# Three mixture-of-experts layers run on gathered token-expert pairs, with the weights of a tile addressed by registers

### What is the reference?

```python
# layer 1 (softmax, top 2 of 7, hidden 352)
out = shared_out                                   # _expert(x, sg, su, sd)
scores, idx = top_k(softmax(x @ wr.T + rb), 2)
scores = scores / scores.sum(axis=-1, keepdims=True)
w = sum(scores[..., None] * one_hot(idx, 7), axis=-2)
for e in range(7):
    out = out + w[..., e:e + 1] * _expert(x, rg[e], ru[e], rd[e])
...
# layer 2 (top 2 of 8, hidden 256): the same with shared = silu(x @ Sg) * (x @ Su) @ Sd
...
# layer 3 (top 1 of 4, hidden 512, no shared expert, no weight)
expert_idx = argmax(h @ router_w, axis=-1)
for e in range(4):
    gate_raw, value = split(h @ expert_wv[e], 2, axis=-1)
    y = gate_raw * sigmoid(gate_raw) * value @ expert_proj[e]
    out = out + where((expert_idx == e)[..., None], y, 0.0)
```

### Which lines change?

The three expert phases are replaced by a routed phase; the shared experts stay as they were. The router is computed to its end first. From it VectorE and TensorE work out, for each chosen pair of token and expert, a row in a list sorted by expert, in which every expert begins on a multiple of 128 rows. GpSimd writes the tokens' rows (128 values, the pair's number and its weight) to that list in HBM by indirect DMAs of 128 rows each: 32, 32 and 16 in the three layers. The list is then read back in tiles of 128 rows that belong to one expert each. There are always 38, 39 and 19 tiles, the most that padding can need. A tile is turned, multiplied by gate and up weights (the weights are now the moving operand, 704, 512 and 1024 columns), activated, turned again in 128-wide pieces (3, 2, 4), multiplied by the down weights, weighted, and scattered by one more indirect DMA to its pairs' places in a second HBM array. At the end these answers are read back in order and added to `x`. Which expert's weights a tile takes is the value of a TensorE register; all of a layer's registers are loaded ahead of its first tile. The lists are filled with blank rows by three DMAs during an earlier phase. The next layer's normalization is a phase of its own again.

```diff
@@ -31,6 +32,9 @@
 L1F_EXPERTS, L1F_HID = 7, 352
 L2F_EXPERTS, L2F_HID = 8, 256
 L3F_EXPERTS, L3F_HID = 4, 512
+ROW = C + 2
+ID, SHARE = C, C + 1
+RING = 8
...
+class Dispatch:
+
+    def __init__(self, ph, m, router, experts, keep, bias, softmax, eps, stride):
...
+    def rank_dve(self, dve, m, st):
+        E, p, rank = self.E, self.p, m.rank[:, :, 0:self.E]
+        dve.wait_ge(self.scored, 1)
...
+        other = p.unsqueeze(2).broadcast_to([P, TILES, E, E])
+        dve.tensor_tensor(self.more, other, each(p, E), ALU.is_gt)
+        st.done(dve.tensor_tensor(self.same, other, each(p, E), ALU.is_equal))
+        st.done(dve.tensor_tensor(self.same, self.same, before, ALU.mult))
+        st.done(dve.tensor_tensor(self.more, self.more, self.same, ALU.add))
+        st.done(dve.tensor_reduce(rank, self.more, AX_X, ALU.add))
+        dve.tensor_scalar(m.member[:, 0:TILES, :], rank, self.keep - 0.5, None, ALU.is_lt).then_inc(self.enrolled, 1)
+        for k in range(self.keep):
+            last = dve.tensor_scalar(m.chosen[:, k], rank, float(k), None, ALU.is_equal)
+        st.done(last)
...
+    def place_dve(self, dve, m, st):
+        E = self.E
+        dve.wait_ge(self.counted, 1)
+        st.done(dve.tensor_tensor(m.filled[:, :, :], each(self.earlier[:, TILES], TILES), row(m.k["full"], E), ALU.is_gt))
+        st.done(dve.tensor_reduce(m.tiles_of[:, :], m.filled[:, :, :], AX_X, ALU.add))
+        before = m.k["before"].rearrange("p (e f) -> p e f", f=8)[:, 0:E, 0:E]
+        st.done(dve.tensor_tensor(m.first_parts[:, :, :], row(m.tiles_of[:, :], E), before, ALU.mult))
+        st.done(dve.tensor_reduce(m.first[:, :], m.first_parts[:, :, :], AX_X, ALU.add))
+        place = self.same.rearrange("p t e f -> p (t e f)")[:, 0:TILES * E].rearrange("p (t e) -> p t e", e=E)
+        st.done(dve.scalar_tensor_tensor(out=place, in0=row(m.first[:, :], TILES), scalar=float(P),
+                                         in1=self.earlier[:, 0:TILES], op0=ALU.mult, op1=ALU.add))
+        st.done(dve.tensor_tensor(m.part[:, :, :, :], m.chosen[:, :, :, :],
+                                  place.unsqueeze(1).broadcast_to([P, self.keep, TILES, E]), ALU.mult))
+        dve.tensor_reduce(m.share[:, :, :], m.part[:, :, :, :], AX_X, ALU.add).then_inc(self.steps, 1)
+        st.n += 1
+        dve.wait_ge(self.steps, st.n)
+        dve.tensor_copy(m.slot[:, :, :], m.share[:, :, :]).then_inc(self.placed, 1)
+
+    def list_dve(self, dve, m, st, tiles):
+        E = self.E
+        st.done(dve.tensor_tensor(m.last[:, :], m.first[0:1, :], m.tiles_of[0:1, :], ALU.add))
+        st.done(dve.tensor_tensor(m.passed[:, :, :], m.last[:, :].unsqueeze(1).broadcast_to([1, tiles, E]),
+                                  m.k["order"][0:1, 0:tiles].unsqueeze(2).broadcast_to([1, tiles, E]), ALU.is_le))
+        st.done(dve.tensor_reduce(m.owner[:, :], m.passed[:, :, :], AX_X, ALU.add))
+        dve.tensor_scalar(m.table[:, :], m.owner[:, :], E - 1.0, float(self.stride), ALU.min,
+                          ALU.mult).then_inc(self.listed, 1)
...
+class Mail:
+
+    def __init__(self, nc, name, experts, keep):
+        self.experts, self.keep, self.tiles = experts, keep, most_tiles(experts, keep)
+        self.sent = nc.dram_tensor(f"{name}_sent", (self.tiles * P, ROW), F32, kind="Internal").ap()
+        self.answer = nc.dram_tensor(f"{name}_answer", (keep * TOK + self.tiles * P, C), F32, kind="Internal").ap()
...
+def routed_phase(nc, m, name, mail, w, src, hidden, bias=None, softmax=True, eps=None, shared=False, residual=None, fetch=None):
+
+    E, K, J = mail.experts, mail.keep, mail.tiles
...
+    units = [(g, i) for g in range(GROUPS) for i in range(N)] if shared else []
+    U = len(units)
+
+    def weights(r, at, n):
+        return w["experts"][:, at:(E - 1) * stride + at + n][:, ds(r, n)]
...
+        @ph.block.sync
+        def _(sp):
+            if fetch is not None:
+                sp.dma_start(*fetch).then_inc(fetched, 16)
+            sp.wait_ge(sent, 16 * K * TILES)
+            for j in range(J):
+                if j >= RING:
+                    sp.wait_ge(left[j % RING], 16 * (j // RING))
+                sp.dma_start(m.arrived[:, j % RING, :], mail.sent[j * P:(j + 1) * P, :]).then_inc(arrived[j % RING], 16)
+            for n in range(RING):
+                sp.wait_ge(left[n], 16 * ((J - n + RING - 1) // RING))
+            for g in range(GROUPS):
+                for k in range(K):
+                    at = k * TOK + g * GROUP
+                    sp.dma_start(m.back[:, k, g * GT:(g + 1) * GT, :],
+                                 mail.answer[at:at + GROUP, :].rearrange("(t p) c -> p t c", p=P)).then_inc(returned[g], 16)
+            if fetch is not None:
+                sp.wait_ge(fetched, 16)
+
+        @ph.block.gpsimd
+        def _(pool):
+            pool.tensor_copy(m.staged[:, :, :, ID].bitcast(I32),
+                             m.k["home"][:, 0:K * TILES].rearrange("p (k t) -> p k t", k=K)).then_inc(homed, 1)
+            pool.wait_ge(homed, 1)
+            pool.wait_ge(copied, K)
+            pool.wait_ge(route.placed, 1)
+            for k in range(K):
+                for t in range(TILES):
+                    pool.indirect_dma_start(
+                        out=mail.sent[:, :], out_offset=bass.IndirectOffsetOnAxis(ap=m.slot[:, k, t:t + 1], axis=0),
+                        in_=m.staged[:, k, t, :], in_offset=None).then_inc(sent, 16)
+            for j in range(J):
+                pool.wait_ge(answered, j + 1)
+                pool.indirect_dma_start(
+                    out=mail.answer[:, :],
+                    out_offset=bass.IndirectOffsetOnAxis(ap=m.arrived[:, j % RING, ID:SHARE].bitcast(I32), axis=0),
+                    in_=m.leaving[:, j % RING, :], in_offset=None).then_inc(left[j % RING], 16)
+
+        @ph.block.tensor
...
+            def turn(j):
+                pe.wait_ge(arrived[j % RING], 16 * (j // RING + 1))
+                if j >= 1:
+                    pe.wait_ge(taken, j)
+                pe.transpose(m.pO[:, 0:P], m.arrived[:, j % RING, 0:C],
+                             m.k["ident"]).then_inc(turned, 1)
+
+            def grow(j, r):
+                pe.wait_ge(taken, j + 1)
+                if j >= 2:
+                    pe.wait_ge(crossed, j - 1)
+                tokens = m.tokT[:, j % 2, :]
+                if together:
+                    pe.matmul(prod[:, j % 2, 0:2 * hidden], tokens, weights(r, 0, 2 * hidden), start=True,
+                              stop=True).then_inc(grown, 1)
+                else:
+                    pe.matmul(gate_bank(j), tokens, weights(r, 0, hidden), start=True, stop=True)
+                    pe.matmul(up_bank(j), tokens, weights(r, hidden, hidden), start=True, stop=True).then_inc(grown, 1)
+
+            def flip(j):
+                pe.wait_ge(crossed, j + 1)
+                if j >= 2:
+                    pe.wait_ge(hidden_taken, j - 1)
+                for i in range(N):
+                    last = pe.transpose(m.pT[:, j % 2, i * P:(i + 1) * P], m.hid[:, j % 2, lap[i]:lap[i] + P], m.k["ident"])
+                last.then_inc(flipped, 1)
+
+            def shrink(j, r):
+                pe.wait_ge(hidden_taken, j + 1)
+                if j >= 1:
+                    pe.wait_ge(answered, j)
+                for i in range(N):
+                    last = pe.matmul(m.pG[:, 0:C], m.hidT[:, j % 2, i * P:(i + 1) * P],
+                                     weights(r, 2 * hidden + i * C, C), start=i == 0, stop=i == N - 1)
+                last.then_inc(shrunk, 1)
+
+            route.score_pe(pe, m)
+            route.count_pe(pe, m)
+            for u in range(U):
+                expand(u)
+                if u > 0:
+                    contract(u - 1)
+            if shared:
+                contract(U - 1)
+                pe.wait_ge(combined, GROUPS)
+            pe.wait_ge(route.listed, 1)
+            owner = {j: pe.value_load(m.table[0:1, j:j + 1], min_val=0, max_val=(E - 1) * stride) for j in range(J)}
+            for j in range(-1, J + 2):
+                if j + 1 < J:
+                    turn(j + 1)
+                if 0 <= j < J:
+                    grow(j, owner[j])
+                if 0 <= j - 1 < J:
+                    flip(j - 1)
+                if 0 <= j - 2:
+                    shrink(j - 2, owner.pop(j - 2))
+
...
+            for j in range(J + 1):
+                if j < J:
+                    act.wait_ge(grown, j + 1)
+                    act.activation(m.fired[:, j % 2, 0:hidden], gate_bank(j), ACT.Silu).then_inc(fired, 1)
+                if j >= 1:
+                    act.wait_ge(flipped, j)
+                    act.activation(m.hidT[:, (j - 1) % 2, 0:N * P], m.pT[:, (j - 1) % 2, 0:N * P],
+                                   ACT.Copy).then_inc(hidden_taken, 1)
+
...
+            def take(j):
+                dve.wait_ge(turned, j + 1)
+                dve.tensor_copy(m.tokT[:, j % 2, :], m.pO[:, 0:P]).then_inc(taken, 1)
+
```

(173 more changed lines are left out.)

222 lines of the change are left out of this document (145 added, 77 removed).

### What did one profiled run look like?

How to read it: one execution, slowest core, us unless ns; L and a number is a source line. 1 busy time by engine, 2 the same in 40 slices (tenths; PEclk the granted TensorE clock), 3 DMA queues, 4 the chain that set the end, 5 groups by cost and what they waited for, 6 DMA issues and landing times. The chain is left out here.

```text
span 2918.0 us, 43741 instructions
## 1 busy us (share of the span) xinstructions
PE 2365.1 (81%) x15615; PEld 1451.1 (50%) x15616; DVE 1608.4 (55%) x3761; ACT 1263.6 (43%) x2872; POOL 921.0 (32%) x907
## 2 busy tenths in 40 slices
PE   3973677767765887999669799789999998399798
PEld 1432355435631223666447666456666665255565
DVE  5766664476456775434555454545555554666433
ACT  1652465346623675222124322256666665135221
POOL 2312773177302330000000000057767776054000
PEclk9986899889976998999879799989999999689799
DMA  5620000000005230000010000010000000042000
GB/s 140 79 24 6 1 1 1 0 1 1 1 1 113 41 48 1 15 1 1 1 49 1 7 24 1 8 56 1 1 1 1 1 1 1 11 48 33 1 1 15
DMA packets 49828, 54.05 MB, mean 19 GB/s; under 512 B 9264, under 2 KB 47920, under 8 KB 48720
## 3 DMA queue, kind: packets, MB, share of 16 engines
q1 hardware_dynamic: 42992, 41.68, 8.3%
q0 software_dynamic: 4896, 8.81, 0.9%
q10 hardware_dynamic: 1728, 0.79, 0.2%
HBM read 24.25 MB, written 1.05 MB: 9 GB/s over the span
## 5 line engine op out<-in xcount | busy, mean ns | idle before, releaser
L2067 POOL TENSOR_SCALAR L3x_prob<-L3x_prob,L3x_inverse 128x512 f32<-128x512 f32 x256 | 395.5, 1562 | 182.6 <-DVE L3x_inverse L2245 182.6
L1224 DVE TENSOR_TENSOR W_probT<-W_prob,W_pS 128x512 f32<-128x512 f32 (+1 forms) x232 | 159.3, 687 | 341.7 <-ACT W_prob L1196 339.6
L1196 ACT ACTIVATE W_prob<-W_pS 128x512 f32<-128x512 f32 (+1 forms) x232 | 138.4, 596 | 463.1 <-PE W_pS L1159 463.0
L1168 PEld LDWEIGHTS W_pT<-fw,W_probT 128*128 128x128 f32 (+1 forms) x1856 | 242.9, 191 | 115.9 <-issue 105.1
L1168 PE MATMUL W_pT<-fw,W_probT 128*128 128x128 f32 (+1 forms) x1856 | 245.5, 275 | 3.1 <-DVE W_probT L1224 3.1
L2207 DVE CUSTOM_DVE_ANT_0 L3x_prob<-L3x_pS,L3x_mask_now 128x512 f32<-128x512 f32 x256 | 166.0, 686 | 147.4 <-PE L3x_pS L2075 147.4
L1158 PE MATMUL W_pS<-hT,fw 128*128 128x512 f32 (+1 forms) x464 | 240.8, 601 | 0.0
L1159 PE MATMUL W_pS<-hT,fw 128*128 128x512 f32 (+1 forms) x464 | 239.3, 597 | 0.0
L2152 ACT ACTIVATE L3x_prob<-L3x_prob,L3x_row_top 128x512 f32<-128x512 f32 x256 | 183.2, 716 | 73.0 <-DVE L3x_row_top L2207 73.0
L871 DVE TENSOR_REDUCE L1x_row_top<-L1x_pS 128x2 f32<-128x1024 f32 x128 | 155.2, 1223 | 63.0 <-PE L1x_pS L686 62.4
L815 ACT ACTIVATE L1x_prob_by_key<-L1x_pX 128x512 f32<-128x512 f32 x256 | 146.2, 597 | 91.0 <-PE L1x_pX L693 87.5
(11 more groups left out here) (380 smaller groups left out, 5056.5 us busy)
## 6 DMA issues: line engine op xcount, KB each, us to landing
L0x_key_stack<-xw SPq DMA_DIRECT2D x48, 128.0 KB
L1x_key_stack<-xw SPq DMA_DIRECT2D x96, 64.0 KB
L3f_stacks<-L3f_qk_part SPq DMA_DIRECT2D x96, 64.0 KB
fw<-in_f_L3f SPq DMA_DIRECT2D x1, 4483.5 KB, 14.1
fw<-in_f_L1f POOLq DMA_DIRECT2D x1, 4359.0 KB, 15.2
fw<-in_f_L0f POOLq DMA_DIRECT2D x1, 3890.0 KB, 14.7
fw<-in_f_L2f SPq DMA_DIRECT2D x1, 3460.0 KB, 12.0
L0x_query_stack<-xw SPq DMA_DIRECT2D x42, 64.0 KB
```

Of the source, the lines that this page charges most:

```text
L1168: last = pe.matmul(m.pT[:, order % 2, t * C:(t + 1) * C], hidden[0:size, k % 2, t * P:(t + 1) * P], down(i), start=i == 0 and t == 0, stop ...
L1196: act.activation(gated[0:size, k % 2, 0:GROUP], prod[0:size, k % 2, :], func, bias=bias).then_inc(activated, 1)
L1224: ins = dve.tensor_tensor(out, gate, up, ALU.mult)
L2067: pool.tensor_scalar(prob(u, h, t), prob(u, h, t), m.inverse[:, u % 2, h, t:t + 1], None, ALU.mult).then_inc(a.normed, 1)
```

### How long did it take before?

| | us |
|---|---|
| time, median of 3 runs (lowest to highest) | 2914.54 (2911.52 to 2919.23) |
| profiled execution, span | 2918.0 |
| TensorE (PE) busy | 2365.1, 81% |
| VectorE (DVE) busy | 1608.4, 55% |
| ScalarE (ACT) busy | 1263.6, 43% |
| GpSimd (POOL) busy | 921.0, 32% |
| layer 1's expert phase, about 1168 to 1435 in the span | PE busy 259.3 of the first 261 |
| layer 3's expert phase, about 2738 to 2912 | PE busy 171.4 of 174 |

### Did it help?

New time over old: 0.934, so faster.

The changed kernel takes 2724.4 us (median of 4 runs, 2722.7 to 2728.6) against 2916.6 us (4 runs, 2911.5 to 2919.2): a ratio of 0.934, 95% interval 0.932 to 0.936, or 192 us less.

The account below looks back on a forecast made before the run. TensorE was taken as the limit: 553 us of its work go, and 251 + 48 + 45 + 16 + 36 + 60 = 456 us come, saving 97 us, for about 2817 us, range 2735 to 2910.

Parts of the forecast that it names:

- work of TensorE that goes (212 units): Three expert layers: 212 of 232 units at 2.61 us go, 553 us of TensorE time, all on the path.
- gap ahead of tile 0: Before each layer's tiles: 80 scatters at 1.4 us, 112 us, of which shared units hide 52, leaving 60.
- last answers, reading back, adding: Around the tile loops: filling, draining and reading the answers back, 12 us a layer, 36 us.
- router in front, separate normalizations: Around the expert phases: router and slot arithmetic 15 us a layer, 45; two separate normalizations, less replaced tails, 16 with barriers.
- the price of a tile: Tile loops: 2.7, 2.0 and 3.7 us of TensorE in layers 1, 2, 3; 38, 39 and 19 tiles make 251.
- The handover term: Tile loops: an estimated 0.5 us a tile for register addresses and handovers, 48 us.
- The way to slower: GpSimd needs 3 us per indirect DMA, not 1.4; scatters and layer 2's tiles wait; loss of 50, 2965 us; slower 0.12.

### Why the kernel gained twice as much as forecast

The main cause of the gain is TensorE work that is no longer done, in phases that TensorE bounds. Before, each of three expert layers computed every expert for every token, 232 units of 2.61 us; the change drops 212 of them (553 us) and puts 96 tiles in their place, which take 227 us from the first start to the last answer (92 + 69 + 66). The rest of what it adds costs about 140 us, and 186 us of gain remain in the three layers' stretches. With layer 2 alone put back to all experts the kernel took 2777.1 us instead of 2724.4, and layer 2's stretch grew by 46 us, as the traces of the two kernels had said.

The forecast had this mechanism right and the sizes of what is added wrong: it was 89 us short in these stretches (97 against 186). The price of the tiles makes up 72 of them (299 us with handovers against 227, filling and draining included), the router and the separate normalizations 34, and the gap ahead of the tiles takes 17 back. Term by term, in us:

| | forecast | measured |
|---|---|---|
| work of TensorE that goes (212 units) | 553 | 553 (a unit of the shared experts still takes 2.61) |
| 96 tiles, by TensorE's own time | 251 | 227, of which 211 steady periods and 16 filling and draining |
| register addresses and handovers, 0.5 a tile | 48 | 0 in the loops |
| gap ahead of tile 0 | 60 | 77 (25.4 + 26.3 + 25.5) |
| last answers, reading back, adding | 36, with the filling | 36 (13.8 + 13.3 + 9.1), without it |
| router in front, separate normalizations | 45 + 16 | 27, the remainder (553 - 227 - 77 - 36 - 186) |
| saved in the three layers | 97 | 186 |

- **The step that failed: the price of a tile.** It was put at 2.7, 2.0 and 3.7 us of TensorE time with each transpose priced as a float32 matmul of its size, plus 0.5 us for register addresses and handovers, an estimate with no row behind it. Measured steady periods are 2.29, 1.64 and 3.16 us, 211 us for the 38, 39 and 19 tiles instead of 251. A transpose is one instruction of 0.11 us, a float32 matmul of 128 columns two, 0.22. With the tiles' 364 transposes done as matmuls the kernel took 2765.1 us, 41 more, and a tile of layer 1 took 2.75 us: so the 40 us between 251 and 211 are the transposes. The trace of the kernel before had a row for it. This one stands for the 16 transposes of a normalization, with 16 instructions, where 16 matmuls would show 32:

```profile
1162.53 3.68 PE L490 MATMUL W_pS<-const,xn 128*128 128x128 f32 x16 [8.16 <-DVE xn L381]
```

- **The handover term was zero.** In layer 1's tile loop TensorE is busy 89.9 of 91.4 us. With the expert of each tile fixed at build time, and so no register in any address, the loops did not become shorter (84.5 us against 83.4 in layer 1). With matmuls for transposes, TensorE's extra work came out in full as time, so no wait between engines lay in the loops to absorb it. Each engine works on another tile at any time, and TensorE nearly always has the next one's work ready. What registers do cost, 14 us, lies ahead of the loops.
- **The router was priced too high.** 15 us a layer were added for it, as if all of it had been hidden before. But the product of token features and router weights (5 to 7 us of TensorE) and the softmax's first steps stood ahead of the first unit's product in the kernel before as well, and in the changed one the arithmetic of the list's rows runs beside the first shared unit's matmuls. From the start of the normalization to the first product (in layer 3: to the finished table) it took 20.9, 22.7 and 28.0 us before and 29.5, 33.2 and 29.5 after: 20.6 us more instead of 45. This is read from the traces; no run tests it by itself.
- **The gap ahead of tile 0 lacked a wait.** 60 us were forecast from scatters alone at an estimated 1.4 us each. They take 1.26, and with the registers out of the way the gaps come to 63 us (13.7 + 24.1 + 25.5), so that part was sized well. The kernel has 77. In layers 1 and 2 the gap is filled by something that the sum did not hold: the registers of all tiles, loaded one after another on TensorE's queue, 0.65 us each, 25 us in which the engine does no matmul. The Trainium skill, page "DMA: Bandwidth & Descriptors", section "Latency and other measured facts", gives a `tensor_load` a floor of about 600 ns; the spacing of 0.65 us here is close to it, while the load by itself shows 0.30. Left out alone, the loads are worth 14 us and the scatters 8; left out together, 74 (2650.4 us). With each register loaded just before its tile instead, the time is the same within its spread (2727.2 us, 2712.9 to 2728.1): in that run's trace 15 us are won ahead of the loops and 10 lost in them.
- **The way to slower did not come near.** The forecast feared 3 us for each indirect DMA on GpSimd, which would have made the kernel about 50 us slower than before. One holds GpSimd for 0.96 us, with 0.30 us to the next. Nor did GpSimd bound layer 2's tiles, which take 1.64 us each.
- **Outside the three layers** the spans differ by another 11 us in the changed kernel's favour, 5 of them before layer 1. Phases that no edit touches moved by as much between the profiled runs: layer 1's normalization starts at 1151.0 us in the changed kernel, at 1156.1 in the kernel before, and at 1156.5 in the variant without scatters and loads, whose phases up to there are the changed kernel's. So this is not put down to the change.

### What carries over to other kernels?

Where an engine is the bound, price the new work by that engine's instructions as the old trace shows them, each kind by its own row (transposes apart from matmuls), and add nothing for handovers inside a pipelined loop unless a row shows idle time in one. Look for the cost of a gather scheme ahead of its loop instead: here TensorE was busy nearly all of the loops, and 77 us lay in three gaps, in each of which the bounding engine did nothing. When two waits run side by side, leaving out either one says little about their joint worth (14 and 8 us against 74), so leave out both as well. Serial register loads were free where the engine waited anyway: layer 3's 19 loads, 12 us, ended before its list had arrived, and its wait of 28.2 us was the same without them. Moving the loads into the loop won nothing that the times resolve.

### What did the runs show of the hardware that was not expected?

- A register load from SBUF on TensorE's queue takes 0.65 us from one to the next while no matmul is queued. With one load a tile inside the loop, layer 1's steady period stayed 2.29 us and layer 3's loop did not grow (55.3 us against 55.4), but layer 2's loop, with periods of 1.64 us, grew by 7.5 us for 39 loads (70.1 against 62.6). The loads must run ahead of the matmuls for that; how far ahead they can run was not measured.
- An indirect DMA of 128 rows of 520 bytes holds GpSimd for 0.96 us, a small direct one on the same queue for 0.55; the rows land 2.3 us after the issue, no later than those of a small direct DMA (2.4).
- The profile books register loads to no engine. The idle time that they make is booked to "issue", here 25.5 us at a stretch, and only the line's own instructions show what it was.
